# Attention weights in a graph network: a reciprocal on VectorE replaced by a logarithm and an exponential on ScalarE, head by head

**Profile.** How to read it: one execution, slowest core, us unless ns; L and a number is a source line. 1 busy time by engine, 2 the same in 40 slices (tenths; PEclk the granted TensorE clock), 3 DMA queues, 4 the chain that set the end, 5 groups by cost and what they waited for, 6 DMA issues and landing times. The chain is left out here.

```text
span 7484.1 us, 107155 instructions
## 1 busy us (share of the span) xinstructions
PE 5228.1 (70%) x20515; PEld 2968.0 (40%) x20515; DVE 4244.8 (57%) x11933; ACT 2038.3 (27%) x4740; POOL 4607.0 (62%) x4338
## 2 busy tenths in 40 slices
PE   0265555555648888877765999677399977747997
PEld 0143343434435555544442444344144433323333
DVE  1244444444435555545556666344666659988998
ACT  0122222222223333323321222344122224421111
POOL 0377777777756666657752555777155567733555
PEclk9688888888879999988887999898699989978999
DMA  7444444444436666649972445677144559944554
GB/s 313 60 102 100 98 95 100 99 99 100 96 105 187 181 178 175 177 135 294 299 240 85 151 158 161 203 249 248 64 146 155 160 182 297 298 140 127 155 162 135
DMA packets 829284, 1217.86 MB, mean 163 GB/s; under 512 B 179424, under 2 KB 381126, under 8 KB 826847
## 3 DMA queue, kind: packets, MB, share of 16 engines
q1 hardware_dynamic: 520197, 734.30, 31.5%
q0 software_dynamic: 181984, 248.06, 15.8%
q10 hardware_dynamic: 127008, 234.48, 8.5%
HBM read 703.84 MB, written 560.34 MB: 169 GB/s over the span
## 5 line engine op out<-in xcount | busy, mean ns | idle before, releaser
L1718 POOL DMA_INDIRECT src_rows_g<-x_rows,gidx_g x1176 | 1230.6, 1046 | 389.2 <-issue 338.9
L2202 POOL DMA_INDIRECT x_rows<-rows_n,sidx_n x784 | 797.5, 1017 | 869.3 <-ACT node_scores L2277 527.6
L2233 PE MATMUL p_sum_n<-scaled_n,gat_f 128*128 128x512 f32 x2352 | 1085.8, 605 | 0.0
L757 POOL DMA_INDIRECT sums_out<-rev_rows,ridx x392 | 642.5, 1639 | 228.0 <-issue 149.7
L2316 DVE TENSOR_TENSOR scaled_n<-difference_n,p_wide_n 128x512 f32<-128x512 f32 x1176 | 726.8, 679 | 38.2 <-DMA difference_n<-differences 26.8
L2233 PEld LDWEIGHTS p_sum_n<-scaled_n,gat_f 128*128 128x128 f32 x2352 | 459.3, 195 | 586.9 <-issue 579.1
L2202 POOL DMA_INDIRECT out<-normal_n,sidx_n x392 | 385.4, 983 | 464.2 <-DVE normal_n L1173 367.8
L1408 POOL DMA_INDIRECT slot_rows<-new_rows,places x392 | 396.2, 1011 | 249.5 <-DVE places L1564 115.7
L2218 PE MATMUL p_wide_n<-pieces_n,sel 12*128 12x512 bf16 x1176 | 391.9, 386 | 220.4 <-DMA pieces_n<-pieces_table 133.2
L2267 ACT ACTIVATE new_t_n<-sums_t_n,bias_cols 128x512 f32<-128x512 f32 x294 | 212.1, 722 | 1222.7 <-DVE sums_t_n L2337 1222.7
L958 DVE TENSOR_TENSOR hidden<-hid,b_edge 128x256 f32<-128x256 f32 x392 | 166.5, 425 | 662.0 <-PE hid L850 662.0
(11 more groups left out here) (323 smaller groups left out, 10473.6 us busy)
## 6 DMA issues: line engine op xcount, KB each, us to landing
alone_in_g<-x_first_t SPq DMA_DIRECT2D x294, 256.0 KB
differences<-difference_g ACTq DMA_DIRECT2D x294, 256.0 KB
difference_n<-differences SPq DMA_DIRECT2D x294, 256.0 KB
ends_t_n<-nodes_t SPq DMA_DIRECT2D x294, 256.0 KB, 3.3
x_rows<-alone_rows_g ACTq DMA_DIRECT2D x196, 272.0 KB
hidden_before_t<-hid_cols SPq DMA_DIRECT2D x98, 512.0 KB, 3.7
hidden_before<-hidden_before_t SPq DMA_DIRECT2D x98, 512.0 KB, 3.9
nodes_t<-ends_next_n ACTq DMA_DIRECT2D x196, 256.0 KB
```

The costliest lines, as they stand in the source:

```text
L757: pool.indirect_dma_start(sums_out[:, :], bass.IndirectOffsetOnAxis(ap=ridx[:, half, k:k + 1], axis=0), rev_rows[:, half, k, :], None, com ...
L1718: pool.indirect_dma_start(rows[:, slot, c, :], None, x_rows[:, :], bass.IndirectOffsetOnAxis(ap=gidx[:, slot, c:c + 1], axis=0)).then_inc( ...
L2202: pool.indirect_dma_start(table[:, :], bass.IndirectOffsetOnAxis(ap=sidx[:, slot, c:c + 1], axis=0), normal[:, slot, c, :] if last else ro ...
L2233: mm = nc.tensor.matmul(p_sum[place][:, :], s.gat_f[:, layer, h * D:(h + 1) * D], scaled[:, place, h, :], start=False, stop=h == HEADS - 1)
```

**Starting point.**

| What | Value |
|---|---|
| Median of 3 runs (lowest to highest) | 7486.76 us (7473.26 to 7487.08) |
| The profiled execution: its time, and the span in the trace | 7485.84 us, 7484.1 us |
| Busy share of the span: PE, DVE, ACT, POOL | 70%, 57%, 27%, 62% |
| Mean granted TensorE clock | 0.891 of full speed |
| Stretch 3891 to 4017 us, `attention_weights` of the first layer: DVE busy | 97.99 of 126.00 us |
| The same stretch: PE, ACT, POOL busy | 10.17, 13.40, 0.00 us |

**Task.**

```python
def gat_conv(x, src, dst, W_l, a_src, a_dst, b_l):
    n = x.shape[0]
    h = (x @ W_l).reshape(n, H, -1)                  # H = 4 heads
    alpha_s = (h * a_src).sum(-1)
    alpha_d = (h * a_dst).sum(-1)
    e = jax.nn.leaky_relu(alpha_s[src] + alpha_d[dst], NEG_SLOPE)
    m = jax.ops.segment_max(e, dst, num_segments=n)
    ex = jnp.exp(e - m[dst])
    den = jax.ops.segment_sum(ex, dst, num_segments=n)
    alpha = ex / den[dst]
    msg = alpha[:, :, None] * h[src]
    out = jax.ops.segment_sum(msg, dst, num_segments=n)
    return out.mean(axis=1) + b_l
...
for i in range(L):                                   # L = 3 layers
    y = gat_conv(x, src, dst, W[i], att_src[i], att_dst[i], bias[i])
    x = y + y @ skip_W[i] + skip_b[i]
    if i != L - 1:
        x = jax.nn.relu(x)
```

**Change tried.** The subtraction of the maximum, the exponential, the sum with the node's own term, the casts and the remainders are issued per head, with one semaphore count for each head. The exponentials are written to `theirs`, while `edge` keeps the shifted scores. Instead of `edge / HEADS * reciprocal(sum)` on VectorE, the weight is `exp(edge - ln(HEADS * sum))`: the logarithm and the second exponential run on ScalarE and the subtraction on VectorE. The scans of the sum wait per head, and the subtraction for the own term stands after those for the edges.

```diff
--- before.py
+++ after.py
@@ -1937,8 +1937,8 @@
         little = s.ident[0:2 * HEADS, 0:2 * HEADS]
 
         with phase(nc, f"att{layer}", "nodes_turned", "theirs_copied", "own_ready", "edges_turned", "cols_ready",
-                   "rows_turned", "rows_ready", "cols_turned", "shifted", "exped", "pieces_left", "pieces_cut",
-                   "stored", "step") as (block, q):
+                   "rows_turned", "rows_ready", "cols_turned", "shifted", "exped", "own_exped", "summed", "logged",
+                   "scaled_down", "pieces_left", "pieces_cut", "stored", "step") as (block, q):
             @block.tensor
             def _(pe):
                 for k in range(2 * HEADS):
@@ -1967,16 +1967,25 @@
                 for h in range(HEADS):
                     act.wait_ge(q.nodes_turned, HEADS + h + 1)
                     nc.scalar.copy(theirs[:, h, :], banks[HEADS + h][0:n_q, :]).then_inc(q.theirs_copied, 1)
-                act.wait_ge(q.shifted, 2)
-                nc.scalar.activation(edge[:, :, :], edge[:, :, :], ACT.Exp).then_inc(q.exped, 1)
-                nc.scalar.activation(own[:, :, :], own[:, :, :], ACT.Exp).then_inc(q.exped, 1)
+                for h in range(HEADS):
+                    act.wait_ge(q.shifted, h + 1)
+                    nc.scalar.activation(theirs[:, h, :], edge[:, h, :], ACT.Exp).then_inc(q.exped, 1)
+                act.wait_ge(q.shifted, HEADS + 1)
+                nc.scalar.activation(own[:, :, :], own[:, :, :], ACT.Exp).then_inc(q.own_exped, 1)
+                for h in range(HEADS):
+                    act.wait_ge(q.summed, h + 1)
+                    nc.scalar.activation(behind[:, h, :], top[:, h, :], ACT.Ln, scale=float(HEADS)).then_inc(q.logged, 1)
+                for h in range(HEADS):
+                    act.wait_ge(q.scaled_down, h + 1)
+                    nc.scalar.activation(top[:, h, :], edge[:, h, :], ACT.Exp).then_inc(q.pieces_left, 1)
                 for n in range(PIECES):
-                    act.wait_ge(q.pieces_left, n + 1)
-                    nc.scalar.copy(pieces[:, :, n, :], (top, ahead, behind)[n][:, :, :]).then_inc(q.pieces_cut, 1)
+                    for h in range(HEADS):
+                        act.wait_ge(q.pieces_left, HEADS * n + h + 1)
+                        nc.scalar.copy(pieces[:, h, n, :], (top, ahead, behind)[n][:, h, :]).then_inc(q.pieces_cut, 1)
 
             @block.sync
             def _(sp):
-                sp.wait_ge(q.pieces_cut, PIECES)
+                sp.wait_ge(q.pieces_cut, PIECES * HEADS)
                 sp.dma_start(pieces_table.rearrange("(b h n) i -> b (h n i)", h=HEADS, n=PIECES),
                              pieces.rearrange("q h n i -> q (h n i)")).then_inc(q.stored, 16)
                 sp.wait_ge(q.stored, 16)
@@ -2019,6 +2028,8 @@
                     start = -BIG if op == ALU.max else 0.0
                     back_by, on_by = (s.reset_l, s.reset_f) if op == ALU.max else (s.goes_q, s.same_q)
                     for h in range(HEADS):
+                        if op == ALU.add:
+                            dve.wait_ge(q.exped, h + 1)
                         steps.then(v.tensor_tensor_scan(behind[:, h, ::-1], back_by[:, ::-1], values[:, h, ::-1], start,
                                                         join, op))
                         steps.then(v.tensor_tensor_scan(ahead[:, h, :], on_by[:, :], values[:, h, :], start, join, op))
@@ -2080,26 +2091,24 @@
                 steps.then(v.scalar_tensor_tensor(theirs[:, :, :], own[:, :, :], -1.0, edge[:, :, :], ALU.mult, ALU.max))
                 steps.wait()
                 both_ways(1, theirs, ALU.max)
-                steps.then(v.scalar_tensor_tensor(own[:, :, :], own[:, :, :], -1.0, top[:, :, :], ALU.mult, ALU.subtract))
-                steps.then(v.tensor_tensor(edge[:, :, :], edge[:, :, :], top[:, :, :], ALU.subtract))
-                steps.wait()
-                dve.sem_inc(q.shifted, 2)
-                dve.wait_ge(q.exped, 1)
-                both_ways(2, edge, ALU.add)
-                dve.wait_ge(q.exped, 2)
-                steps.then(v.tensor_tensor(top[:, :, :], top[:, :, :], own[:, :, :], ALU.add))
-                steps.wait()
-                steps.then(v.reciprocal(top[:, :, :], top[:, :, :]))
-                steps.wait()
-                steps.then(v.scalar_tensor_tensor(top[:, :, :], edge[:, :, :], 1.0 / HEADS, top[:, :, :], ALU.mult,
-                                                  ALU.mult))
-                steps.wait()
-                dve.sem_inc(q.pieces_left, 1)
+                for h in range(HEADS):
+                    v.tensor_tensor(edge[:, h, :], edge[:, h, :], top[:, h, :], ALU.subtract).then_inc(q.shifted, 1)
+                v.scalar_tensor_tensor(own[:, :, :], own[:, :, :], -1.0, top[:, :, :], ALU.mult, ALU.subtract
+                                       ).then_inc(q.shifted, 1)
+                dve.wait_ge(q.shifted, HEADS + 1)
+                both_ways(2, theirs, ALU.add)
+                dve.wait_ge(q.own_exped, 1)
+                for h in range(HEADS):
+                    v.tensor_tensor(top[:, h, :], top[:, h, :], own[:, h, :], ALU.add).then_inc(q.summed, 1)
+                for h in range(HEADS):
+                    dve.wait_ge(q.logged, h + 1)
+                    v.tensor_tensor(edge[:, h, :], edge[:, h, :], behind[:, h, :], ALU.subtract).then_inc(q.scaled_down, 1)
+                dve.wait_ge(q.scaled_down, HEADS)
                 for n, (left, rest) in enumerate(((top, ahead), (ahead, behind))):
-                    dve.wait_ge(q.pieces_cut, n + 1)
-                    steps.then(v.tensor_tensor(rest[:, :, :], left[:, :, :], pieces[:, :, n, :], ALU.subtract))
-                    steps.wait()
-                    dve.sem_inc(q.pieces_left, 1)
+                    for h in range(HEADS):
+                        dve.wait_ge(q.pieces_cut, HEADS * n + h + 1)
+                        v.tensor_tensor(rest[:, h, :], left[:, h, :], pieces[:, h, n, :], ALU.subtract
+                                        ).then_inc(q.pieces_left, 1)
 
 
 def weigh_nodes(nc, s, layer, differences, nodes_t, nodes_t_next, goes_table, pieces_table, slot_rows, table):
```

**Outcome.** The kernel now needs 0.79% less time.

The changed kernel took 7422.92 us (median of 4 runs, 7410.27 to 7428.70) beside 7481.07 us for the kernel before (median of 4 runs, 7473.26 to 7487.08): 58.15 us less, a ratio of 0.9921 with a 95% interval of 0.9903 to 0.9938. In microseconds that interval is about 46 to 73. The forecast was 7437 us in a range of 7418 to 7451, and the measured time lies in that range, 5 us above its lower end. The forecast was taken off 7486.76 us, the median of the first three runs before; with the fourth run that median is 7481.07 us.

A forecast was written before the change was run, and what follows sets the result against it. VectorE and ScalarE working in turns between barriers, in three layers, were taken as the bound; savings of 1.7 and 15 us made some 16.7 us a layer, 50 us in all, giving 7437 us, range 7418 to 7451.

The forecast's parts named there:

- The first term: Subtraction of the maximum to first scan of the sum: 4.8 us instead of 6.5, exponentials under subtractions, saving 1.7 us a layer.
- The second term: Addition of the own term to end of last cast: about 13 us instead of 28.2, saving 15 us a layer.
- the casts and remainders: End of the second stretch: a pipeline over heads, in about 6.3 us in place of 10.6.
- The steps inside it: Within the second stretch: additions end after 2.5 us, logarithms at about 3.2, exponentials at about 6.7.
- The price of four steps by head on ScalarE: In the second stretch, four ScalarE steps by head cost about 2.0 us, as the four copies did.
- The table load of 1.28 us ahead of the second exponential: Between logarithms and second exponentials in the second stretch: a load of 1.28 us, not hidden under other work.
- The load of the logarithm's table: Table load for the logarithm on ScalarE: comes ahead of its wait and is hidden.
- The way to end slower: Long loops after each phase get a lower TensorE clock, giving back some 65 us, for 7502 us; chance of slower 0.03.

**Why the prediction was right.**

**The main cause.** In each of three layers the steps that finish the attention weights run between barriers with next to nothing beside them (in the first layer TensorE was busy 0.82 us of this stretch before, GpSimd and the DMA engines not at all), and from the subtraction of the maximum to the store of the weights they took 56.24 us before and 39.11 us after. That is 17.13 us a layer and 51.4 us in all, of a measured 58.2 us (46 to 73). The larger part is the reciprocal, a single instruction of 12.95 us a layer. With only it and its product replaced by logarithm, subtraction and exponential, all heads at once, a layer's stretch fell to 47.15 us, by 9.09 us; with the split already in place, the same swap took off 10.75 us (49.86 to 39.11). With only the split by head, and the reciprocal kept, the stretch fell to 49.86 us, by 6.38 us. The 1.66 us that 9.09 and 6.38 leave of the 17.13 come only when both are there, 1.1 us of them in the casts and remainders: from the first cast to the end of the last these took 6.32 us in the changed kernel and 7.35 us with the reciprocal kept on VectorE.

**What bounds the stretch.** The prediction said that VectorE and ScalarE work in turns and that every microsecond lost there comes off the end. Five kernels with lengths of the stretch between 39 and 56 us agree with that: in all four comparisons with the kernel before, three times the difference in length lies within the interval of the measured saving, though these intervals are 14 to 27 us wide. A reciprocal of 12.95 us put back with its result unused lengthened the stretch by 12.03 us a layer and took most of the gain away again, leaving 12.4 us of it.

**The first term, 1.7 us a layer from the start of the subtraction to the first scan.** Measured: 3954.63 to 3959.36, 4.73 us in place of 6.53 us, so 1.80 us. The exponentials by head run under VectorE's subtractions, as was said, and the wait of 2.03 us for them is gone.

**The second term, 15 us a layer from the sums to the last cast.** Measured: 12.89 us (3980.83 to 3993.72) in place of 28.21 us, so 15.3 us. Two thirds and more of it, 11.1 us, lie ahead of the first cast, where reciprocal and product stood; the casts and remainders, predicted at 6.3 us in place of 10.6, took 6.3 us, in place of 10.5 by the rows before (3999.71 to 4010.23).

Why the reciprocal was worth replacing is seen in its row: 12.95 us for 98x2048, where the addition just ahead of it, of the same shape, took 2.29 us, a ratio of 5.7. The Trainium skill, "VectorE: DVE Perf Modes", in its walkthrough of the 8-slice pipeline, describes the reciprocal as an iterative divide with a repeat count of 8. A price well above that of an addition fits that description; what happens inside the instruction no run here shows.

**The steps inside it.** The logarithms were to end 3.2 us after the start of the sums and the exponentials 6.7 us after it; they ended at 3.16 us (3983.99) and 6.66 us (3987.49). The price of four steps by head on ScalarE, 2.0 us, was low: four exponentials or casts back to back took 2.16 to 2.19 us, and four that follow VectorE's instructions, which come one in 0.6 us, 2.44 us. It cost little, as the last logarithm ends soon after the last sum in either case. The table load of 1.28 us ahead of the second exponential, said to stand in the open, cost 1.09 us: with an unused reciprocal on VectorE the load fell under it, and from the start of the subtractions of the logarithm to the first cast it was 3.06 us in place of 4.15. Without the split the load cost nothing, since VectorE's subtraction of 2.29 us was longer. The load of the logarithm's table, at 3961.29, lies under the scans, as predicted.

The Trainium skill, "ScalarE: Activation LUTs", in its section on table sets, says that a logarithm followed by an exponential needs one load, as one set holds both. Here the trace differs, and it decides: the sequence exponential, logarithm, exponential had a load ahead of the logarithm and another between the logarithm and the exponential in every layer. Its section on what a table load costs gives about 1283 ns for the instruction, and the trace agrees with 1.28 us; of the further drain that it adds to a switch the rows show nothing, as the load began 0.02 us after the last logarithm and the exponential 0.01 us after the load.

**The 14 us between the forecast and the measured time.** The forecast was a saving of 50 us taken off 7486.76 us; with a fourth run the median before came out at 7481.07 us, 5.7 us lower. The three stretches saved 51.4 us, 1.4 us more than forecast. The other 6.8 us, 58.2 less 51.4, lie outside the stretches, where the prediction had nothing moving. That the time still fell inside the range, 5 us above its lower end, is in part luck: what the traces bear out is the saving in the stretches. In the two traces the difference of the spans, 57.1 us, has 5.7 us outside the three stretches: the loops between the second and the third took 1332.2 us before and 1324.2 us after, 8 us less, and the rest of the program 2.2 us more. That did not come back in the kernels nearest to it: in the changed kernel with an unused reciprocal in each phase the same stretch took 1331.4 us, with the reciprocal kept and the rest by head 1329.0, with the swap alone 1328.6. And the part ahead of the first phase's change, whose code is the same in all five kernels, ended anywhere from 3941.1 to 3962.0 us. All that lies outside the three stretches took 7315.4 us before, 7309.7 us after, and 7298.7, 7312.7 and 7320.9 us with the reciprocal kept, with the swap alone and with the unused reciprocal. So executions vary by more than these 6.8 us in loops that the change doesn't touch, and the interval of the ratio holds 51.4 us. Whether a small part of the 6.8 us is real can't be told from these runs.

**The way to end slower** was that the long loops, entered at another moment, get a lower TensorE clock and give the gain back; its price, some 65 us, stood without a row behind it. The mean granted clock was 0.891 of full speed before and 0.895 after, and the loops after the last phase took 713.7 us before and 714.3 us after. It didn't happen.

**What to carry to other kernels.**

Where two engines take turns between barriers, the sum of the rows on that chain is the forecast, and one instruction several times longer than its neighbours of the same shape is the first thing to look for: here a reciprocal of 12.95 us among steps of 2.29 us, which ScalarE, idle at that time, could do as a logarithm and an exponential, with one subtraction left to VectorE. Splitting a chain into independent parts overlaps the engines only as far as they share the work: with the reciprocal still on VectorE the split gave 6.38 us, with it gone the split gave 8.04 us more than the swap alone (47.15 to 39.11). When the gain is a per cent or less, compare the changed stretch in the traces, which repeated to 0.01 us here, as the whole time of one kernel varied by 0.2 to 0.5% from its lowest to its highest run.

**What was not expected of the hardware.**

The loops that no kernel changed vary more between executions than was allowed for: the stretch from the start to the first changed instruction took 3941.1, 3951.5, 3954.0, 3954.6 and 3962.0 us in five profiled executions, 21 us apart, while the serial stretches on VectorE and ScalarE repeated to 0.01 us in all three layers.

What a table load cost here was what was left of it once the other engine's work was over: the same 1.28 us instruction cost 1.09 us a layer where heads were pipelined and nothing where all four heads were done at once, because there ScalarE waited for VectorE anyway, with 1.06 us to spare.
